# Inversion by columns in five pieces, load waits taken one by one, new orders on all engines

## The edit

Five things in one edit.

- The inversion is stored turned: `solve` holds the columns of the triangle, `solved_rows` the rows of the inverse. It works from the last block column to the first, so both operands of its multiplications have neighbouring elements innermost, and the diagonal blocks are copied over once, turned.
- For the two chunks of one window the inversion works on one half, after two operations pick each partition's own columns (and two more pick its scale).
- The inversion is five pieces of VectorE's plan (`inva` to `inve`) where it was one, with other pieces in between.
- The turned inverses are stored with the transpose's own row order, and ScalarE's `place` reads them with a stride.
- At the front each load has its own semaphore where TensorE, VectorE and GpSimd waited for four loads together; `y` puts its low-rank products last; ScalarE calls Silu once on a zeroed tile, and TensorE does 13 products of that tile, before anything has landed. The plans of all four engines are new, and `mixed` moves into freed memory.

```diff
-        solve = sb("solve", [P, MARGIN + 2 * NB * SKEW])
+        PITCH = NB * SKEW
+        solve, solved_rows = sb("solve", [P, 2 * PITCH]), sb("solved_rows", [P, 2 * PITCH])
-        compact = sb("compact", [P, WIN, HALF])
+        compact = sb("compact", [P, HALF, WIN])
...
         TENSOR_PLAN = """
-            lora 0, y 0, q 0, k 0, lora 1, v 0, y 1, gram 0, gates 0, q 1, k 1, lora 2, v_tok 0, y 2, map 0,
-            map 1, q 2, gates 1, k_tok 0, v 1, v 2, solved 0, gram 1, answer_own 0, add_state 0, v_tok 1, old 1,
...
+            lora 0, y 0, k 0, v 0, q 0, lora 1, y 1, gates 0, k_tok 0, q 1, k 1, v_tok 0, map 0, map 1, gram 0,
+            map 2, map 3, gates 1, v 1, lora 2, gram 1, y 2, solved 0, k 2, add_state 0, answer_own 0, v_tok 1,
...
         VECTOR_PLAN = """
-            conv_q 0, pick 0, conv_k 0, pair_k 0, conv_v 0, weigh 0, grid 0, turn 0, norm 0, conv_q 1, v_tok 0,
-            lanes 0, conv_k 1, invert 0, turn 1, pair_k 1, conv_v 1, conv_q 2, keep 0, grid 1, lanes 1, right 1,
-            v_tok 1, invert 1, keep 1, sums 0, conv_k 2, right 2, weigh 1, conv_v 2, normal 0, pair_k 2, turn 2,
...
+            conv_k 0, pick 0, conv_q 0, conv_v 0, pair_k 0, turn 0, norm 0, lanes 0, conv_q 1, conv_k 1,
+            v_tok 0, weigh 0, grid 0, inva 0, pair_k 1, invb 0, turn 1, invc 0, invd 0, inve 0, weigh 1, grid 1,
+            conv_v 1, lanes 1, keep 0, inva 1, invb 1, v_tok 1, right 1, invc 1, invd 1, inve 1, keep 1,
...
-            sp.dma_start(AsT[:, :, :], w_as).then_inc(first_loaded, 16)
+            sp.dma_start(AsT[:, :, :], w_as).then_inc(rank_loaded, 16)
             load_x(0)
-            sp.dma_start(col[:, :], columns).then_inc(first_loaded, 16)
-            sp.dma_start(WbaseT[:, :, :], w_base).then_inc(first_loaded, 16)
-            sp.dma_start(BsT[:, :], w_bs).then_inc(first_loaded, 16)
+            sp.dma_start(col[:, :], columns).then_inc(columns_loaded, 16)
+            sp.dma_start(WbaseT[:, :, :], w_base).then_inc(base_loaded, 16)
+            sp.dma_start(BsT[:, :], w_bs).then_inc(mix_loaded, 16)
...
+            def invert_column(c, k):
+
+                n = BLK * k
+                low, at = HALF - n, HALF - n - BLK
+                shape = [P, BLK, n, n]
+                heads = range(halves_of(c))
+                columns = [cells(solve, c)[:, h, :].rearrange("p (s r) -> p s r", r=HALF) for h in heads]
+                answer = [cells(solved_rows, c)[:, h, :].rearrange("p (r s) -> p r s", s=HALF) for h in heads]
+                part = [prod[:, h, 0:BLK * n * n].rearrange("p (q r s) -> p q r s", q=BLK, r=n) for h in heads]
+                multiplied = [0, 0]
+                after(made[c])
+                for h in heads:
+                    multiplied[h] = tick(dve.tensor_tensor(
+                        part[h], columns[h][:, at:low, low:HALF].rearrange("p q (u s) -> p q u s", u=1).broadcast_to(shape),
+                        answer[h][:, low:HALF, low:HALF].rearrange("p (u r) s -> p u r s", u=1).broadcast_to(shape), ALU.mult))
+                for h in heads:
+                    after(multiplied[h])
+                    made[c] = tick(dve.tensor_reduce(answer[h][:, low:HALF, at:low].rearrange("p r q -> p q r"), part[h],
+                                                     AX_X, ALU.add))
...
-                grid_used[c] = tick(dve.transpose(compact[:, :, :].rearrange("p x t -> p t x"), grid[:, :, :]))
+                grid_used[c] = tick(dve.transpose(compact[:, :, :], grid[:, :, :]))
...
                 for h in range(2):
-                    last = act.activation(inverse[:, slots(c), :, h, :].rearrange("p s x t -> p (s x) t"), compact[:, 0:n, :],
+                    first = h * n if n < WIN else 0
+                    last = act.activation(inverse[:, slots(c), :, h, :].rearrange("p s x t -> p (s x) t"),
+                                          compact[:, :, first:first + n].rearrange("p t x -> p x t"),
                                           ACT.Copy, scale=const["other_sign"][:, h:h + 1])
...
+            act.wait_ge(spare_ready, 1)
+            act.activation(early[:, :], spare[:, 0:1], ACT.Silu)
             act.wait_ge(cond_ready, 1)
...
+            def early_work(n):
+
+                for _ in range(n):
+                    pe.matmul(banks[:, CHAIN, 2 * P:3 * P], spare, spare, start=True, stop=True, skip_group_check=True)
...
                 if c == 0:
-                    pe.wait_ge(first_loaded, 64)
+                    pe.wait_ge(rank_loaded, 16)
...
+            pe.wait_ge(spare_ready, 1)
+            early_work(EARLY)
```

More of the change, by code:

```diff
@@ L120, in build @@
         mapT = sb("mapT", [P, CB, B, C])
+        early = sb("early", [P, 1])
         pick_cond = sb("pick_cond", [P, OPG, B])
@@ L221, in build @@
-        SCALAR_PLAN = """
[L222 to L233, removed]
@@ new lines, in build @@
+            map 2, map 3, gates 1, v 1, lora 2, gram 1, y 2, solved 0, k 2, add_state 0, answer_own 0, v_tok 1,
+            old 1, v 2, answer_state 1, q 2, solved 1, k_tok 1, k_tok 2, lora 3, lora 4, add_state 1,
+            answer_own 1, y 3, old 2, solved 2, k 3, add_state 2, q 3, answer_state 2, old 3, answer_state 3,
+            v 3, solved 3, gates 2, answer_own 2, v_tok 2, add_state 3, oT 0, gram 2, old 4, y 4, answer_own 3,
+            v 4, solved 4, add_state 4, x2 0, gates 3, old 5, q 4, gram 3, solved 5, k 4, add_state 5, oT 1,
@@ new lines, in build @@
+            answer_state 4, answer_own 4, x2 1, answer_state 5, answer_own 5, z_tok 0, old 6, k_tok 3, z 0,
+            k_tok 4, fc1 0, fc0 0, solved 6, v_tok 3, add_state 6, drive0 0, old 7, drive 0, solved 7, z_tok 1,
+            gates 4, z 1, add_state 7, fc0 1, gram 4, old 8, fc1 1, drive0 1, solved 8, oT 2, answer_state 6,
+            answer_own 6, x2 2, answer_state 7, answer_own 7, add_state 8, drive 1, old 9, z_tok 2, k_tok 5,
+            solved 9, z 2, add_state 9, fc1 2, answer_state 8, old 10, oT 3, fc0 2, solved 10, x2 3,
@@ new lines, in build @@
+            answer_own 8, drive0 2, z_tok 3, answer_state 9, answer_own 9, z 3, add_state 10, drive 2, old 11,
+            fc1 3, solved 11, k_tok 6, k_tok 7, oT 4, answer_state 10, answer_state 11, add_state 11,
+            answer_own 10, x2 4, old 12, fc0 3, z_tok 4, solved 12, answer_own 11, drive0 3, add_state 12,
+            drive 3, old 13, z 4, v_tok 4, answer_state 12, oT 5, fc1 4, answer_state 13, solved 13, fc0 4,
+            add_state 13, answer_own 12, answer_own 13, old 14, x2 5, solved 14, drive0 4, add_state 14,
@@ new lines, in build @@
+            drive 4, old 15, answer_state 14, answer_state 15, oT 6, solved 15, z_tok 5, x2 6, z 5,
+            answer_own 14, answer_own 15, fc0 5, z_tok 6, fc1 5, z 6, drive0 5, drive 5, oT 7, fc0 6, x2 7,
+            fc1 6, z_tok 7, drive0 6, z 7, drive 6, fc0 7, fc1 7, drive0 7, drive 7"""
+        SCALAR_PLAN = """
+            lora 0, y 0, k 0, q 0, v 0, lora 1, silu_k 0, silu_q 0, square 0, silu_v 0, y 1, tanh 0, k_tok 0,
+            q 1, k 1, silu_q 1, map 0, silu_k 1, square 1, map 1, map 2, map 3, tanh 1, v 1, lora 2, place 0,
+            y 2, update 0, silu_v 1, k 2, v 2, q 2, k_tok 1, lora 3, update 1, k_tok 2, place 1, osq 0,
+            silu_q 2, y 3, update 2, silu_v 2, lora 4, silu_k 2, k 3, square 2, q 3, v 3, tanh 2, update 3,
+            silu_k 3, silu_q 3, square 3, silu_v 3, y 4, osq 1, v 4, update 4, oT 0, x2 0, tanh 3, q 4,
+            update 5, k 4, oT 1, x2 1, osq 2, z_tok 0, z 0, k_tok 3, k_tok 4, place 2, fc1 0, update 6, fc0 0,
+            silu_k 4, silu_q 4, square 4, silu_v 4, drive 0, update 7, z_tok 1, z 1, tanh 4, fc0 1, fc1 1, oT 2,
+            update 8, x2 2, osq 3, drive 1, z_tok 2, update 9, z 2, k_tok 5, place 3, fc1 2, oT 3, fc0 2, x2 3,
+            update 10, z_tok 3, z 3, osq 4, drive 2, place 4, fc1 3, update 11, k_tok 6, oT 4, k_tok 7, x2 4,
+            fc0 3, z_tok 4, osq 5, update 12, drive 3, z 4, oT 5, fc1 4, update 13, fc0 4, osq 6, update 14,
+            x2 5, drive 4, oT 6, update 15, z_tok 5, x2 6, z 5, osq 7, fc0 5, z_tok 6, fc1 5, z 6, drive 5,
+            oT 7, fc0 6, x2 7, fc1 6, z_tok 7, z 7, drive 6, fc0 7, fc1 7, drive 7"""
@@ new lines, in build @@
+        VECTOR_PLAN = """
+            conv_k 0, pick 0, conv_q 0, conv_v 0, pair_k 0, turn 0, norm 0, lanes 0, conv_q 1, conv_k 1,
+            v_tok 0, weigh 0, grid 0, inva 0, pair_k 1, invb 0, turn 1, invc 0, invd 0, inve 0, weigh 1, grid 1,
+            conv_v 1, lanes 1, keep 0, inva 1, invb 1, v_tok 1, right 1, invc 1, invd 1, inve 1, keep 1,
+            conv_q 2, sums 0, right 2, conv_v 2, conv_k 2, keep 2, normal 0, pair_k 2, right 3, conv_k 3,
+            turn 2, conv_q 3, keep 3, conv_v 3, weigh 2, v_tok 2, lanes 2, right 4, sums 1, pair_k 3, conv_v 4,
+            keep 4, grid 2, inva 2, turn 3, right 5, invb 2, normal 1, invc 2, keep 5, invd 2, right 6, inve 2,
```

(134 more changed lines are left out.)

64 lines of the change are left out of this document (19 added, 45 removed).

## What the kernel has to compute

```python
y  = x @ W_base.T + b_base + lora(x, cond) * 2.0        # per sequence, 256 tokens, 256 channels
q, k, v = (silu(short_conv(y @ W.T, conv)) for ...)     # 4 taps, 16 heads of 16
q, k = l2norm(q), l2norm(k); beta = sigmoid(y @ Wb.T)
def step(S, (q_t, k_t, v_t, b_t)):                      # the delta rule, token after token
    v_new = (v_t - k_t @ S) * b_t
    S = S + outer(k_t, v_new)
    return S, q_t @ S
x = x + rmsnorm(o) @ Wo.T
z = x @ mix(cond, weight * mask).T + bias
h = square(relu(z @ W_fc.T)); d = h @ W_proj.T
x = x + spikes(d, 5 steps) / 5
```

## Baseline

| what | before |
|---|---|
| time, median of 2 runs (lowest to highest) | 256.05 us (255.88 to 256.22) |
| the profiled execution: its own time / span of its slowest core | 253.55 us / 251.8 us |
| spans of the eight cores | 247.9 to 251.8 us |
| busy: TensorE / its weight loads | 213.0 us (85%) / 189.3 us (75%) |
| busy: VectorE / ScalarE / GpSimd | 160.7 us (64%) / 120.2 us (48%) / 96.0 us (38%) |
| mean granted TensorE clock of that core | 0.941 |

### Profiler output for the unedited kernel

How to read it: one execution, slowest core, us unless ns; L and a number is a source line. 1 busy time by engine, 2 the same in 40 slices (tenths; PEclk the granted TensorE clock), 3 DMA queues, 4 the chain that set the end, 5 groups by cost and what they waited for, 6 DMA issues and landing times.

```text
span 251.8 us, 10338 instructions; the slowest of 8 cores (247.9 to 251.8 us)
## 1 busy us (share of the span) xinstructions
PE 213.0 (85%) x4480; PEld 189.3 (75%) x4480; DVE 160.7 (64%) x368; ACT 120.2 (48%) x277; POOL 96.0 (38%) x230
## 2 busy tenths in 40 slices
PE   0697987589986999987798799989979979899991
PEld 0595875469974897976797579978967878789891
DVE  0047989996999888899639597749974222130333
ACT  0359666427647756583328126514334624255240
POOL 1007087358645074690187560350052314140100
PEclk9999995979997999999769689999999999999997
DMA  5999300000000000000000000000000000000000
GB/s 120 269 331 328 148 3 0 3 0 7 3 0 3 3 7 3 4 3 3 5 0 23 7 4 3 3 23 5 0 23 25 5 4 3 5 23 0 23 21 21
DMA packets 3932, 9.20 MB, mean 37 GB/s; under 512 B 560, under 2 KB 2224, under 8 KB 3504
## 3 DMA queue, kind: packets, MB, share of 16 engines
q1 hardware_dynamic: 3888, 8.55, 11.1%
HBM read 7.50 MB, written 1.05 MB: 34 GB/s over the span
## 4 chain that ended last, share of the span: by engine, by line
PE 56%; DVE 29%; issue 7%; ACT 3%; DMA 2%; POOL 1%; SPq 1%; DVEq 0%; ACTq 0%
PE banks L1137 9%; PE banks L1127 8%; PE banks L1017 8%; DVE prod L582 7%; PE banks L927 7%; PE banks L1046 5%; DVE solve L587 4%; PE banks L1002 4%; PE banks L1085 3%; PE banks L1109 3%; DVE acc L455 3%; PE banks L981 3%; DVE solve L571 3%; DVE prod L569 2%; PE banks L967 2%
## 5 line engine op out<-in xcount | busy, mean ns | idle before, releaser
L455 DVE SCALAR_TENSOR_TENSOR acc<-pre,col,acc 128x256 f32<-128x256 f32 (+1 forms) x90 | 33.1, 435 | 16.4 <-ACT acc L719 16.0
L927 PE MATMUL banks<-yT,WqkvT 128*128 128x256 f32 (+1 forms) x120 | 30.4, 411 | 8.2 <-DVE gate_tok L467 4.1
L302 POOL TENSOR_SCALAR by_pair<-kq,cst 128x512 f32<-128x512 f32 (+1 forms) x20 | 28.5, 1437 | 21.0 <-ACT kq L744 21.0
L927 PEld LDWEIGHTS banks<-yT,WqkvT 128*128 128x128 f32 x120 | 23.7, 236 | 11.9 <-DVE gate_tok L467 4.5
L1127 PE MATMUL banks<-region,WfcT 128*128 128x128 f32 x256 | 31.2, 277 | 0.0
L1127 PEld LDWEIGHTS banks<-region,WfcT 128*128 128x128 f32 x256 | 29.6, 192 | 0.8 <-issue 0.6
L614 DVE TENSOR_TENSOR state<-banks,cst 128x512 f32<-128x512 f32 x15 | 10.4, 690 | 21.6 <-PE banks L1046 21.3
L582 DVE TENSOR_TENSOR prod<-solve 128x64 f32<-128x64 f32 (+2 forms) x30 | 21.6, 764 | 0.2
L1046 PE MATMUL banks<-update,k_tok 128*128 128x128 f32 x120 | 17.4, 290 | 1.0 <-issue 1.0
L1137 PE MATMUL banks<-region,WprojT 128*128 128x128 f32 x128 | 17.8, 298 | 0.0
L1017 PE MATMUL banks<-update,scores 32*32 32x16 f32 x1024 | 12.5, 181 | 5.7 <-issue 5.7
(11 more groups left out here) (112 smaller groups left out, 448.3 us busy)
## 6 DMA issues: line engine op xcount, KB each, us to landing
region<-w_map SPq DMA_DIRECT2D x1, 2048.0 KB, 12.8
WfcT<-w_fc SPq DMA_DIRECT2D x1, 1024.0 KB, 16.7
WprojT<-w_proj SPq DMA_DIRECT2D x1, 1024.0 KB, 19.9
out<-region SPq DMA_DIRECT2D x8, 128.0 KB, 1.7
WqkvT<-w_qkv SPq DMA_DIRECT2D x3, 256.0 KB, 5.9
xT<-x SPq DMA_DIRECT2D x3, 256.0 KB, 8.1
cst<-consts SPq DMA_DIRECT2D x1, 330.0 KB, 7.0
xT<-x SPq DMA_DIRECT2D x2, 128.0 KB, 6.2
```

The costliest lines, as they stand in the source:

```text
L302: last = eng.tensor_scalar(by_pair[:, 0:n, :, at:at + HALF], kq[:, 0:n, :, i, :], const["pair"][:, pair:pair + 1], None, ALU.mult)
L455: done[a] = tick(dve.scalar_tensor_tensor(out=part, in0=pre[:, c % 2, s, a * B:(a + 1) * B, k:k + n], scalar=taps[:, s, a, k:k + 1], in1=p ...
L927: last = pe.matmul(dst[:, a * cols:(a + 1) * cols], WqkvT[:, "kqv".index(s), k, a * P:(a + 1) * P], yT[:, c % 2, k, 0:cols], start=(k == 0 ...
```

## On the chip

Change in run time: -5.9%.

| what | before | after |
|---|---|---|
| time, median of all executions | 255.89 us (10) | 243.1 us (11) |
| ratio, 95% interval | 1 | 0.9413 (0.9354 to 0.9472), 15.0 us off |
| profiled execution: time / span of its slowest core | 253.55 / 251.8 us | 241.74 / 239.9 us |
| TensorE busy / of it the early products | 213.0 / none | 214.9 / 5.9 us |
| VectorE / ScalarE / GpSimd busy | 160.7 / 120.2 / 96.0 us | 149.2 / 121.7 / 93.9 us |

By the medians of all executions the ratio is 0.950, 12.8 us off; where a reading turns on the choice, both figures are given.

What follows compares the result with a forecast made beforehand. TensorE was taken to bound most of the span, busy 213.0 of 251.8 us. Front 2.3, first inversion 4.0, wide inversions 1.0 and orders 0.7 sum to 8.0 us off, so 248.0 us, range 240.5 to 254.5.

Steps and rivals of the forecast that it cites:

- TensorE bounds the span: Most of the span: TensorE busy 213.0 of 251.8 us; gain is some 39 us idle plus the lower clock's cost.
- The front, 2.3 us: Start of the kernel: 1.3 us for the table load and about 1.0 us for the landing, 2.3 us off.
- The landing: Front: TensorE waits for four loads until 6.5 us; the low-rank product needs only two, about 1.0 us gained.
- one table load of 1.28 us: Front: the first eviction waits for ScalarE's table load; the early Silu takes it away, 1.3 us gained.
- The first inversion, 10 to 11 us for 15.3, and 4.0 us of it at the end: VectorE, 35.74 to 51.07 us: one half, neighbouring elements shorten it; with pieces set between, 4.0 us reach the end.
- The three wide ones 1.0 us: Three wide inversions: strides alone give about 1.5 us each, but TensorE has other work beside them; 1.0 us in all.
- the last one nothing: Last, narrow inversion: shorter too, but TensorE is nearly full there, so no gain.
- The reason named for it: Inversions: operands with neighbouring elements innermost are cheaper, 693 ns for 512 elements against 1047 ns with a stride.
- The orders, 0.7 us: New orders can mend or make stalls; 0.7 us counted as mended between 119 and 150 us.
- The stretch from 119 to 150 us: TensorE there: 4.3 us idle and a clock of 0.78, costing about 6.8 us; 0.7 us counted as mended.
- The strided read of ScalarE, some tenths: ScalarE's strided read: costs some tenths of a us, in few places.
- The other side, 257 us by a second stretch at the lower clock: Recurrence: new order opens a second stretch like 119 to 150 us, about 257 us; slower by over 2%: 0.06.

## Review

### Why the forecast of the time was right and its largest terms too small

The main cause: the shorter inversion and the new front (single load waits, low-rank products last, early Silu, early products) each took some us off, and their gains add up. With the new inversion alone the kernel took 0.972 of the time before (7.1 us off), with the new front alone 0.979 (5.5 us off), with both under the old orders 0.955 (11.6 us off, of 15.0 in all). The inversion acts where the forecast put it, on the path to the first unit: alone it brought the first state that VectorE keeps forward by 5.5 us (54.8 against 60.3 us, medians of the eight cores). The front's gain is not explained by that path: alone it brought this state forward by 0.6 us, and yet shortened the span by 5.4 us. How it gets there stays open. The new orders bring the rest, 3.4 us by the ratios (0.941 in all) but only 0.5 us by the medians of all executions (0.952 and 0.950), and only with both: with either of them missing the changed kernel took about 250 us or more.

The forecast was 248.0 us with a range of 240.5 to 254.5. Measured were 243.1 us as median; 15.0 us came off by the ratio and 12.8 by the medians, where the sum had 8.0. The time lay in the range because the range was wide; the sum itself was 5 to 7 us short.

- *TensorE bounds the span, so the gain is its idle time and what the lower clock costs.* The account of the slowest cores agrees. Its own work fell from 213.0 to 209.0 us, the rest of the span from 38.8 to 30.9 us (the early products counted as rest); 4.0 + 7.9 is the 11.9 us between the two spans.
- *The front, 2.3 us.* Too small: 5.5 us alone (4.4 by the medians). Two steps failed. The landing was taken as 1.0 us: with single waits, the early Silu and no early products the first product started at 3.97 instead of 6.64 us, 2.7 us earlier. And the early Silu was counted as one table load of 1.28 us: the kernel before had two, one ahead of the first eviction at 7.92 us and one ahead of the first Silu at 17.62 us, and the early one replaces both. 2.7 + 1.3 + 1.3 make 5.3 us, and that kernel was 5.2 us faster by the ratio (0.980; 3.7 us by the medians). Not all of the sum arrives, though: the first inversion started 4.2 us earlier there (32.1 against 36.3 us, medians of the eight cores), as TensorE waited for the next weights instead, 1.2 us on the slowest core. The forecast read the last load's landing and guessed the first ones', and it took the table load that the chain names; the second one hides there as 1.13 us of "issue" at 17.78 us.
- *The early products.* The forecast gave them no term. They run until 6.7 us, past the first landing: without them the first real product started at 3.76 us. Alone on the kernel before they changed nothing (0.995, interval across 1): TensorE had to wait behind them, 1.3 and 1.8 us, and its granted clock fell, to a mean of 0.63 from 13 to 20 us. In the changed kernel, where TensorE waits at most 0.9 us between them and 20 us (slowest core), the first projections run at 0.12 us a piece for 0.24 before, and without them it took 248.2 us, 5 us more by the medians. The Trainium skill, "TensorE: Matmul & The Clock Gate", Part 1, says of this clock that "the default state is throttled, and activity releases the throttle". The trace agrees: the 26 early records take 0.23 us each and the products right behind them 0.15 us.
- *The first inversion, 10 to 11 us for 15.3, and 4.0 us of it at the end.* Its length was right: 10.7 us with the new inversion alone, 9.0 us of its own operations in the changed kernel. Both 15.3 and 10.7 hold a wait for GpSimd (2.2 and 1.6 us), so the inversion itself went from about 13 to about 9 us. The 4.0 us were too small: with the new inversion alone 5.5 us were there at the first kept state.
- *The three wide ones 1.0 us, the last one nothing.* About right, as far as the trace tells: with the new inversion alone the lead grew from 5.5 us at the first kept state to 6.9 us at the end, 1.4 us for all that follows; no run separates them. The reason named for it was there, cheaper multiplications on neighbouring elements: 1136 ns became 754 ns for 576 elements. Before, from 104 to 119 us (busy us, mean ns, idle before):

```profile
L582 DVE TENSOR_TENSOR prod<-solve 128x576 f32<-128x576 f32 x2 | 2.2, 1136 | 0.0
```

and after, over the whole span:

```profile
L629 DVE TENSOR_TENSOR prod<-solve,solved_rows 128x576 f32<-128x576 f32 x8 | 5.8, 754 | 0.1
```

- *The orders, 0.7 us.* Not settled: 0.5 us by the medians, 3.4 by the ratios. The stretch from 119 to 150 us was mended: on the slowest core it runs at a clock of 1.00 with 0.5 us idle, where it had 0.78 and 4.3 us. That is the orders' doing, as the four kernels measured with the new orders read 0.99 to 1.00 there and those with the old ones 0.89 to 0.95 (means of the eight cores). By itself it brought no time: with the new inversion and the old front the kernel took 250.4 us under the new orders and 248.7 under the old ones.
- *The strided read of ScalarE, some tenths.* It is dear by itself: 711 ns became 1225 ns for 512 elements, 3.9 us of ScalarE over the ten reads. TensorE waited for it once, 1.7 us. What it cost at the end was not measured.
- *The other side, 257 us by a second stretch at the lower clock.* It came in part and did not decide the time: from 84 to 108 us the slowest core's clock read 0.82 where it had been 1.00, but TensorE was busy 23.0 of these 24 us. The mean of that core rose from 0.941 to 0.956.

Open are how the front shortens the span without an earlier first unit, why on top of the new inversion it is worth 9.5 us under the new orders and 4.5 us under the old ones (6.6 and 5.3 by the medians), and why leaving out the early products costs 5 to 7 us at the end when it costs 0.4 us at the first kept state (slowest cores).

### What to carry to other kernels

Size a joint wait by when each load lands, not by the last one alone, and count every table load that one early call replaces: here 2.7 us and twice 1.28 us. Then follow the path on to the next wait: of these 5.3 us 4.2 reached the first inversion. Products that only wake TensorE's clock changed nothing here where waits of 1.3 and 1.8 us followed them, and were worth 5 to 7 us in a kernel where the waits behind them stayed under 1 us (slowest cores). A lead at the start is not the gain at the end: here 0.6 us at the first unit stood beside 5.4 us at the end, and 6.2 beside 4.4. A new order is worth what the shortened path lets it use: here at most 3.4 us on top of two shorter stages, and nothing with either of them missing.

### What the hardware showed beyond that

TensorE's pace and the granted clock of the profile differ at the start: before, the granted clock reads 1.00 from 0 to 20 us, while the first 16 records of the projections take 0.24 us each and the eight of the same shape from 17.65 us on 0.13 us. The column doesn't show the first stretch at the slow pace; the length of equal products does.

VectorE can be held up by GpSimd. Before, two products of 64 elements inside the first inversion took 2.61 us where the same two take 0.45 us in the second (VectorE's timeline):

```profile
41.03 2.61 DVE L582 TENSOR_TENSOR prod<-solve 128x64 f32<-128x64 f32 x2
```

In that time GpSimd ran one multiplication of the map (its timeline):

```profile
41.14 2.38 POOL L394 TENSOR_TENSOR mapT<-mapT,maskT 128x1024 f32<-128x1024 f32 x1 [1.43 <-ACT mapT L829]
```

VectorE's two products end at 43.6 us, right behind GpSimd's operation at 43.5 us, and all eight cores show the same 2.6 us. The Trainium skill, "SBUF — State Buffer", section "SBUF: two separate sides", calls the pair of ports that the two share "an **exclusive lock**, not a bandwidth split". The trace agrees: VectorE stood for the rest of GpSimd's 2.38 us. After, the same multiplication meets the second inversion and makes one scaling of 512 elements take 2.27 us instead of 0.69; the new order moved this collision, it didn't remove it.
